# An FP4 feed-forward kernel on 8 cores: where the scales of h are split into high and low parts

## What was changed

The split of the scales for tiles 0, 1, 2, 4 and 5 moves from POOL to DVE, where the low part is made in one instruction (scalar_tensor_tensor) without the intermediate h_scaled. In DVE's list, both instructions of every tile now follow directly on the instruction that makes the inverse exponent, also for tiles 3, 6 and 7, where they stood further back. POOL's three instructions for each of five tiles, and the tile h_scaled with its semaphore, are gone. The computed values are the same.

```diff
-        h_scaled = sb("h_scaled", [P, TILES, HB])
...
-        HS_ON_POOL = (0, 1, 2, 4, 5)
...
@@ -430,25 +427,6 @@
                 pool.wait_ge(h_exp_ready, n + 1)
                 pool.wait_ge(dn_half_ready, 1)
                 pool.tensor_tensor(h_out[:, n:n + 1], h_exp[:, n:n + 1], dn_exp_half[:], ALU.mult).then_inc(h_out_ready, 1)
-
-            def scale_times_exponent(n):
-                pool.wait_ge(h_expinv_ready, n + 1)
-                pool.tensor_tensor(h_scaled[:, n], h_scale[:, n], h_expinv[:, n:n + 1].broadcast_to((P, HB)),
-                                   ALU.mult).then_inc(h_scaled_ready, 1)
-
-            def h_scale_high(n):
-                if n >= 1 and n - 1 not in HS_ON_POOL:
-                    pool.wait_ge(h_scale_hi_ready, n)
-                pool.wait_ge(h_expinv_ready, n + 1)
-                pool.tensor_tensor(h_scale_hi[:, n], h_scale[:, n], h_expinv[:, n:n + 1].broadcast_to((P, HB)),
-                                   ALU.mult).then_inc(h_scale_hi_ready, 1)
-
-            def h_scale_low(n):
-                if n >= 1 and n - 1 not in HS_ON_POOL:
-                    pool.wait_ge(h_scale_lo_ready, n)
-                pool.wait_ge(h_scaled_ready, HS_ON_POOL.index(n) + 1)
-                pool.wait_ge(h_scale_hi_ready, n + 1)
-                pool.tensor_tensor(h_scale_lo[:, n], h_scaled[:, n], h_scale_hi[:, n], ALU.subtract).then_inc(h_scale_lo_ready, 1)
 
...
@@ -549,22 +527,13 @@
             h_over_scale(0)
             variance_plus_eps(1, 3)
             rstd(1, 3)
-            h_scale_high(0)
-            scale_times_exponent(0)
-            h_scale_high(1)
-            h_scale_low(0)
             gate_times_up(2)
             z_scale_high(3)
-            scale_times_exponent(1)
             z_scale_low(3)
             z_over_scale(3)
-            h_scale_low(1)
             gate_times_up(3)
             h_over_scale(2)
             h_over_scale(3)
-            scale_times_exponent(2)
-            h_scale_high(2)
-            h_scale_low(2)
             gate_times_up(4)
             out_factor(0)
             out_factor(1)
@@ -572,14 +541,8 @@
             out_factor(2)
             h_over_scale(4)
             h_over_scale(5)
-            scale_times_exponent(4)
-            h_scale_high(4)
-            scale_times_exponent(5)
-            h_scale_low(4)
-            h_scale_high(5)
             add_rows(0)
             gate_times_up(6)
-            h_scale_low(5)
             out_factor(3)
             out_factor(4)
             add_rows(1)
@@ -1114,15 +1077,11 @@
                                   ALU.bitwise_and).then_inc(h_exp_ready, 1)
 
             def h_scale_high(n):
-                if n >= 1 and n - 1 in HS_ON_POOL:
-                    dve.wait_ge(h_scale_hi_ready, n)
                 dve.wait_ge(h_expinv_ready, n + 1)
                 dve.tensor_scalar(h_scale_hi[:, n], h_scale[:, n], h_expinv[:, n:n + 1], None,
                                   ALU.mult).then_inc(h_scale_hi_ready, 1)
 
             def h_scale_low(n):
-                if n >= 1 and n - 1 in HS_ON_POOL:
-                    dve.wait_ge(h_scale_lo_ready, n)
                 dve.wait_ge(h_scale_hi_ready, n + 1)
                 dve.scalar_tensor_tensor(h_scale_lo[:, n], h_scale[:, n], h_expinv[:, n:n + 1], h_scale_hi[:, n], ALU.mult,
                                          ALU.subtract).then_inc(h_scale_lo_ready, 1)
@@ -1303,7 +1262,11 @@
             w_times_scale(4, 1)
             h_round_up(0)
             h_exponent_inverse(0)
+            h_scale_high(0)
+            h_scale_low(0)
             h_exponent_inverse(1)
+            h_scale_high(1)
+            h_scale_low(1)
             h_round_back(0)
             z_block_max(3)
             h_round_up(1)
@@ -1328,6 +1291,8 @@
             h_times_scale(1, 1)
             h_round_up(2)
             h_exponent_inverse(2)
+            h_scale_high(2)
+            h_scale_low(2)
             h_times_scale(1, 0)
             h_round_back(2)
             h_row_top(3)
@@ -1335,10 +1300,11 @@
             h_times_scale(2, 0)
             h_round_up(3)
             h_exponent_inverse(3)
+            h_scale_high(3)
+            h_scale_low(3)
             h_exponent(1)
             h_round_back(3)
             h_block_max(4)
-            h_scale_high(3)
             h_block_scale(4)
             h_exponent(2)
             h_times_scale(2, 1)
@@ -1347,15 +1313,18 @@
             h_exponent(3)
             h_row_top(4)
             h_block_scale(5)
-            h_scale_low(3)
             h_inverse(5)
             h_exponent_inverse(4)
+            h_scale_high(4)
+            h_scale_low(4)
             h_times_scale(3, 1)
             h_exponent(4)
             h_row_top(5)
             h_times_scale(3, 0)
             h_round_up(4)
             h_exponent_inverse(5)
+            h_scale_high(5)
+            h_scale_low(5)
             h_exponent(5)
             h_round_back(4)
             h_round_up(5)
@@ -1373,18 +1342,18 @@
             h_row_top(6)
             h_inverse(7)
             h_exponent_inverse(6)
+            h_scale_high(6)
+            h_scale_low(6)
             h_row_top(7)
             h_round_up(6)
-            h_scale_high(6)
             h_exponent_inverse(7)
+            h_scale_high(7)
+            h_scale_low(7)
             h_round_back(6)
-            h_scale_low(6)
             h_times_scale(6, 0)
             h_times_scale(6, 1)
             h_round_up(7)
-            h_scale_high(7)
             h_round_back(7)
-            h_scale_low(7)
             h_times_scale(7, 0)
             h_times_scale(7, 1)
             h_exponent(6)
```

## The computation

```python
def fp4_quant_dequant(x):                      # along the last dim, blocks of 16
    xb = x.reshape(shape[:-1] + (shape[-1] // BLOCK, BLOCK))
    scale = jnp.maximum(jnp.max(jnp.abs(xb), axis=-1, keepdims=True) / 6.0, 1e-12)
    xn = xb / scale
    idx = jnp.searchsorted(_MID, jnp.abs(xn))
    return (_GRID[idx] * jnp.sign(xn) * scale).reshape(shape)

def fp4_linear(x, w):
    return jnp.einsum('bsk,nk->bsn', fp4_quant_dequant(x), fp4_quant_dequant(w))

x = x + _L0_xattn_ref(_layernorm(x), ctx_1024)       # softmax(x ctx^T) ctx
z = _layernorm(x)
h = silu(fp4_linear(z, w_gate)) * fp4_linear(z, w_up)   # 704 hidden values a row
x = x + fp4_linear(h, w_down)
```

## The kernel as it stood

| | before |
|---|---|
| time, median of 3 runs | 131.32 us (131.24 to 131.71) |
| span of the profiled execution (core 4, the slowest of 8) | 129.0 us; cores 127.6 to 129.0 |
| DVE busy | 111.7 us (87%), 229 instructions |
| PE busy | 86.9 us (67%) |
| POOL busy | 81.6 us (63%), 100 instructions |
| ACT busy | 69.0 us (53%) |
| DVE's part of the chain of work that ended last | 54% |
| POOL's three small operations of the split, x5 each | scaled 2.2 us, high 2.6 us, low 3.2 us |

### Profiler output for the unedited kernel

One profiled execution on the slowest core, in us unless ns is written; L12 is line 12 of the kernel. 1 busy time (PEld: TensorE's weight loads), 2 busy tenths in 40 slices (PEclk: granted clock), 3 DMA queues, 4 the chain that ended last, 5 costly groups with the idle time before them and its releaser, 6 DMA issues.

```text
span 129.0 us, 1848 instructions; the slowest of 8 cores (127.6 to 129.0 us)
## 1 busy us (share of the span) xinstructions
PE 86.9 (67%) x552; PEld 57.2 (44%) x552; DVE 111.7 (87%) x229; ACT 69.0 (53%) x122; POOL 81.6 (63%) x100
## 2 busy tenths in 40 slices
PE   0334259339508787499954997782999988176991
PEld 0324127326507583255423564260475766145670
DVE  0747999899999998999999999995999999999401
ACT  3012377465339743678435977474396670757240
POOL 6009496994966907276635779659987997483230
PEclk9999999999999999999997699999599999997799
DMA  3799970000000000000000000000000002002022
GB/s 87 195 268 281 293 279 0 0 3 0 0 0 0 0 3 5 3 0 0 0 0 5 0 3 0 0 0 0 0 5 0 0 0 84 3 0 81 0 81 81
DMA packets 2968, 5.67 MB, mean 44 GB/s; under 512 B 336, under 2 KB 720, under 8 KB 2960
## 3 DMA queue, kind: packets, MB, share of 16 engines
q1 hardware_dynamic: 2960, 5.57, 13.8%
HBM read 4.52 MB, written 1.05 MB: 43 GB/s over the span
## 4 chain that ended last, share of the span: by engine, by line
DVE 54%; issue 21%; POOL 8%; PE 7%; DMA 6%; SPq 1%; DVEq 0%; POOLq 0%
DVE h_max L1089 6%; DMA w_v<-w_gu_dram 6%; DVE h_hl L1153 4%; DVE w_grid L961 4%; DVE h_grid L1145 4%; DVE w_max L881 4%; PE att_ps L1558 3%; DVE z L1065 3%; DVE z_max L1032 2%; DVE h L1137 2%; DVE ln_stats L840 2%; POOL h L422 2%; PE att_ps L1561 2%; DVE z L1027 2%; DVE h_inv L1099 2%
## 5 line engine op out<-in xcount | busy, mean ns | idle before, releaser
L1535 PE MATMUL gu_ps<-wgu,zT 128*128 128x512 f16 (+1 forms) x144 | 34.1, 385 | 2.4 <-ACT up L699 2.3
L1535 PEld LDWEIGHTS gu_ps<-wgu,zT 128*128 128x128 f16 x144 | 14.0, 102 | 16.7 <-issue 6.3
L422 POOL TENSOR_TENSOR h<-h,h_inv 128x704 f32<-128x704 f32 x7 | 13.2, 1886 | 8.8 <-DVE h_inv L1099 8.2
L400 POOL TENSOR_TENSOR w_v<-w_v,w_inv 128x1024 f32<-128x1024 f32 (+2 forms) x5 | 9.5, 1907 | 10.7 <-DVE w_inv L904 10.4
L417 POOL TENSOR_TENSOR h<-up,silu 128x704 f32<-128x704 f32 x7 | 13.8, 1967 | 1.9 <-ACT up L699 1.9
L706 ACT ACTIVATE h_mag<-h 128x704 f32<-128x704 f32 x8 | 6.3, 790 | 12.8 <-POOL h L422 11.8
L713 ACT ACTIVATE hT<-hT_ps 128x640 f16<-128x640 f16 (+1 forms) x16 | 11.5, 751 | 3.1 <-PE hT_ps L1546 3.0
L881 DVE TENSOR_REDUCE w_max<-w_v 128x32 f32<-128x512 f32 (+3 forms) x6 | 7.9, 1325 | 4.7 <-DMA w_v<-w_gu_dram 4.7
L1089 DVE TENSOR_REDUCE h_max<-h 128x44 f32<-128x704 f32 x8 | 11.2, 1396 | 0.0
L1546 PE MATMUL hT_ps<-ident,h_hl 128*128 128x128 f16 x88 | 7.2, 232 | 5.5 <-DVE h_hl L1153 5.5
L1419 PE MATMUL att_ps<-ctxT_c,xT_in 128*128 128x65 f32 x32 | 7.9, 424 | 4.1 <-DMA xT_in<-xT_dram 4.1
(11 more groups left out here) (147 smaller groups left out, 234.3 us busy)
## 6 DMA issues: line engine op xcount, KB each, us to landing
x_in<-x_dram SPq DMA_DIRECT2D x4, 256.0 KB, 9.3
xT_in<-xT_dram SPq DMA_DIRECT2D x4, 256.0 KB, 9.2
out_dram<-x SPq DMA_DIRECT2D x3, 256.0 KB, 2.0
w_v<-w_dn_dram SPq DMA_DIRECT2D x2, 352.0 KB, 9.5
w_v<-w_gu_dram SPq DMA_DIRECT2D x2, 256.0 KB, 3.5
w_v<-w_gu_dram SPq DMA_DIRECT2D x1, 512.0 KB, 7.9
w_v<-w_gu_dram SPq DMA_DIRECT2D x1, 384.0 KB, 9.2
out_dram<-x SPq DMA_DIRECT2D x2, 128.0 KB, 1.7
```

What stands on the lines that cost most here:

```text
L422: pool.tensor_tensor(v, v, over_blocks(h_inv[:, n], CH, CB), ALU.mult).then_inc(h_v_ready[n], 1)
L1535: last = pe.matmul(gu_ps[:, a * P:b * P], zT[q][:, t, zh, c, :], wgu[:, wh, c, a * P:b * P], start=(i == 0), stop=(i == len(steps) - 1))
```

## Measured

Run time went up by 2.0%.

The changed kernel took 134.13 us (133.72 to 134.54) where the kernel before took 131.51 us in the same runs: a ratio of 1.0204, with a 95% interval of 1.017 to 1.0238. It is 2.6 us slower, above the range that was forecast.

What follows compares the result with a forecast made beforehand. The prediction took DVE's list to set the end: its work, its few gaps and what POOL's work costs inside its instructions. +2.0 - 0.5 - 1.0 - 0.5 = 0 gave 131.1 us expected, between 129.9 and 132.5.

Steps and rivals of the forecast that it cites:

- 2.0 us added on DVE: Ten instructions added to DVE's list, a pair for each of five tiles: 1.7 to 2.4 us, booked as +2.0.
- 0.5 us of a closed gap: DVE's gaps ahead of tile 2's high product (1.61 us) and at tile 4 (0.22 us) close; 0.5 of 1.83 counted.
- 1.0 us of relief from POOL: Fifteen instructions leave POOL, its products come earlier, more under DVE's block maxima: 1.0 us less stretching over five tiles.
- 0.5 us gained at tiles 6 and 7: On DVE at tiles 6 and 7, the splits leave the places between the two roundings: 0.5 us less stretching.
- What the forecast hoped for at tile 7: At the kernel's end, DVE's last work, tile 7, releases the last transposes and the down projections; no size of its own.
- The price of a pair on DVE: High and low part of one tile's split on DVE, neighbours overlapping, without disturbance: 0.33 to 0.48 us.

## Afterwards

### Why the prediction was wrong

The forecast was a sum of zero: 2.0 us added on DVE, less 0.5 us of a closed gap, 1.0 us of relief from POOL, and 0.5 us gained at tiles 6 and 7. The measured ratio is 1.0204, 2.6 us slower.

**The main cause is the order of tiles 6 and 7, which the prediction booked as a gain of 0.5 us.** With this reordering alone, and no instruction added to or taken from any engine, the kernel took 1.0172 of the time before (1.012 to 1.0223). With the change in place and only these two tiles in their old order, it took 1.007 (1.0036 to 1.0105) in place of 1.0204. The prediction took tile 7 for the work that releases the last transposes, and expected less stretching where the splits leave the space between the two roundings. The rounding back of tile 6 and the rounding up of tile 7 did get shorter on core 4, from 1.41 to 0.88 us each, but the two low parts got longer, from 0.25 us each to 0.67 and 0.71 us. And what PE stands idle for ahead of its last work are tile 6's products (1.90 us before, 3.28 us after, on core 4), while the new order puts tile 7's split in front of them and packs tile 6's high and low part directly behind its inverse exponent. From tile 7's block maxima to tile 6's high product it took 7.22 us in place of 6.08 us. With tile 7's split moved ahead (and tile 6's low part with it) the kernel took 1.0079, with tile 6's split packed alone 1.0045.

**What the forecast hoped for at tile 7 exists, but on some cores only.** The tail is the stretch from the end of tile 6's products to the end of the last add. In the kernel before, four cores (4 to 7) spent part of it at the lower level of TensorE's clock. Their PE worked without a gap and found tile 7's products ready, 120.76 us for a start at 121.46 us on core 4, so an earlier tile 7 was worth nothing there. The other four stayed at the full clock in the tail, and PE waited 0.33 us for tile 7's high product. With the reordering alone the three full-clock cores had a tail of 7.94 us in place of 8.55 us; but tile 6's products took 0.5 us longer on these cores and came 0.9 us later after tile 7's block maxima, so they lost too. After the whole change all eight cores had a low-clock stretch in the tail, and its mean went from 9.01 to 9.46 us.

**The price of a pair on DVE was too low.** For the high and low part of one tile's split the forecast used 0.33 to 0.48 us, worked out without the waits between neighbours. Packed behind the instruction that it needs, a pair takes 0.58 us: the high part starts 0.18 us after the inverse exponent, in place of 0.06, and the low part 0.28 us after the high part, in place of 0.15. Five are 2.9 us, not 2.0, and packing tile 3's pair, which DVE had already, adds 0.25 us. With tiles 6 and 7 in their old order, spreading the pairs of tiles 0 to 5 took 0.84 us off the stretch of DVE up to tile 7's block maxima (49.62 to 48.78 us); in time the ratio went from 1.007 to 1.0039, with overlapping intervals.

The Trainium skill's page "VectorE: DVE Perf Modes", section "The DRAIN you can't avoid", measured a chain of eight copies and found that a semaphore after each, in place of one after the last, "costs nothing extra". In this case every DVE instruction signals a semaphore, and what differs is whether the next one waits for the result of the one directly ahead: the same rounding instruction was followed 0.92 us later by one that does, and 0.80 us later by one that doesn't. So the page's finding doesn't carry over to such neighbours, and the measurement decides: here the wait costs 0.12 us.

**The closed gap was judged rightly.** Of the 1.61 us that DVE waited for POOL's split of tile 2, 0.95 us came back at once as waiting inside the new high part, which stood still until POOL's h over scale was done. The forecast kept 0.5 of 1.83 us, with a gap of 0.22 us at tile 4 in it; the trace leaves 1.61 - 0.95 = 0.66 us of the large gap.

**The relief of POOL had about the forecast size, but not by the way that was forecast.** With POOL's fifteen instructions put back, writing tiles that nobody reads, the changed kernel rose from a ratio of 1.0204 to 1.0309, about 1.4 us (1.1 us in the traces), where 1.0 us was forecast. The prediction expected POOL's products h to come earlier and more of them to fall under DVE's block maxima. That overlap did grow, from 2.2 to 3.1 us (mean of the cores, all seven products), but it was 3.1 us with POOL's instructions put back too, so the relief doesn't come from it. It shows as less waiting inside DVE's instructions: 1.1 us less in sum (what each took over the shortest of its kind).

**The sum for the five tiles.** In the traces the pairs cost 2.9 + 0.25 us, the gap returned 0.7 us and the relief 1.1 us, which makes 1.4 us. With tiles 6 and 7 in their old order the stretch of DVE up to tile 7's block maxima was 1.4 us longer than before. That the two agree so closely is in part luck, as each term has been read from another place. The time of that kernel rose by 0.9 us (ratio 1.007); its tail was 0.26 us shorter in the profiled execution.

**How DVE and POOL wait for each other.** An h_scale_high of 44 values took 1.45 us when it started at 114.51 us, beside a POOL instruction that ran from 114.53 to 115.92 us; undisturbed it took 0.25 us. Over DVE's splits, three before and eight after, such waiting grew from 1.6 to 5.9 us (what each instruction took over the shortest of its kind, mean of the cores). Over the whole stretch of DVE from its first h_inv to its last product it stayed the same, 11.8 and 11.7 us: the new instructions mostly took over waits that the larger ones had before. The Trainium skill's page "SBUF — State Buffer", section "Who interferes with whom", calls the port pair that DVE and GpSimd share an exclusive lock, held for the whole instruction, for which the other blocks. The trace agrees: the high part ended 0.04 us after POOL's instruction. By its recorded start the high part was even 0.02 us ahead, so the starts don't tell who gets the ports.

What stays open: the reordering alone cost 2.2 us by its ratio (1.6 to 2.9 us). 1.4 us of it stand on DVE in the traces. The spans of all cores in the timed runs rose by 1.6 us in the mean, and those of the slowest cores by 2.4 us, with tails between 7.94 and 10.42 us in the profiled execution and TensorE's granted clock at 1.00 and 0.50 in them. Why the clock falls in the tail on one core and not on another was not found. And no run placed DVE's pairs so that none of them meets a POOL instruction, so how far the move could be made to pay wasn't tried.

### What to carry to other kernels

Before a reordering near the end is booked as a gain, look on every core which product the last engine waits for, and which it finds ready: work that leaves the one it finds ready and goes ahead of the one it waits for is a loss. Here small instructions were cheapest with other work between them and what they need, and dearest directly behind it (0.33 and 0.58 us a pair). Moving small work from a relieved engine to the one that sets the time can lose although the relief is real: compare both prices in the order in which the instructions will stand.

### What the runs showed of the hardware that was not expected

- A DVE instruction that needs the result of the one directly ahead of it starts later by about 0.12 us: 0.92 for 0.80 us behind a rounding of 128x704, 0.28 for 0.15 us behind a high part of 128x44.
- With the packed pair POOL got at its data earlier. POOL's h over scale of tile 3 took 3.64 us before, when DVE's instructions followed each other closely, 3.79 us with the pairs spread, and 2.35 us with the packed pair; the one of tile 7 took 2.08 us before and 1.39 us after. What POOL gained there, DVE's next instruction stood still for. That DVE's short wait is what lets POOL in is not shown: in the kernel before, POOL's h over scale of tile 7 also held up a high part that started at its usual step of 0.80 us behind a rounding (113.63 us, 1.37 us long).
- The same end of the kernel took 7.94 to 10.42 us from core to core in one execution, as TensorE's granted clock stayed at 1.00 or was at 0.50 in it. In the kernel before, PE waited for tile 7's high product only on the four cores that stayed at 1.00 in the tail.
